# Joining the last two second-score steps of each run in the last two attention layers

## The diff under test

In L3 and L4 the last two units' second scores are made in one S piece, unit 4 in banks 2 and 3, unit 5 in banks 0 and 1. S8 is gone in all five plans. In the two B1 plans the n that stood between S6 and S8 or just behind S8 stand behind V2, each ahead of or behind a c that kept its place in the order of the c; the last W of these plans stands behind c9, where it stood ahead of it. No step is added or dropped but the S8.

The diff:

```diff
--- before.py
+++ after.py
@@ -69,7 +69,7 @@
 class Attn:
 
 
-    def __init__(self, name, scale, rel=0, pad=False, causal=False, merge=False):
+    def __init__(self, name, scale, rel=0, pad=False, causal=False, merge=False, tail=False):
         self.name, self.scale, self.rel, self.pad, self.causal = name, scale, rel, pad, causal
         self.dense = not rel
         self.rows_of = (0, 0, 1) if self.dense else (0, 1, 2)
@@ -89,6 +89,8 @@
             firsts = [[k, k + 1] for k in range(0, 2 + early, 2)] + [[k] for k in range(2 + early, n)]
             seconds = [[]] * (2 + early // 2) + [[k] for k in range(n - 2 - early)]
             seconds += [[k, k + 1] for k in range(n - 2 - early, n, 2)]
+        if tail:
+            seconds = [[]] * lag + [[k] for k in range(n - 2)] + [[n - 2, n - 1]]
         firsts += [[] for _ in range(len(seconds) - len(firsts))]
         self.tokens = list(zip(firsts, seconds))
         held = [[]] + [units[1:] for units in firsts]
@@ -101,8 +103,8 @@
 L0 = Attn("l0", HD ** -0.5, rel=WS, pad=True, merge=True)
 L1 = Attn("l1", HD ** -0.5, rel=HH, merge=True)
 L2 = Attn("l2", HD ** -0.5, causal=True, merge=True)
-L3 = Attn("l3", D ** -0.5)
-L4 = Attn("l4", HD ** -0.5)
+L3 = Attn("l3", D ** -0.5, tail=True)
+L4 = Attn("l4", HD ** -0.5, tail=True)
 
 
 LAYERS = L0, L1, L2, L3
@@ -117,11 +119,11 @@
 WITH_A2 = "ScScTWScTWcScWSVWcTWcScScVcV"
 WITH_A3_L2 = "ScScTWScTWcScnWSVWcTWcnScnSnVnVnnnnnn"
 WITH_A3_L0 = "ScScScWTcnScnWScSccnTWSnSnVnSnSnTnSnSSVnV"
-PLAIN = "SnSnWTSnWSWTSWSVTSWSVSWV"
-WITH_B1_NEXT = "nSncSncTSncnWnScWTScSVTcSncSVScnVcnWcc"
-WITH_B1_HIDDEN = "nScnhSchTSchWhScWTScSVTcSncWSVScnVcnWcc"
-WITH_B2_HIDDEN = "SchShTShcWhScTScSVTScSVScV"
-WITH_B2_NEXT = "ScnSnTSncWnScTScSVTScSVScV"
+PLAIN = "SnSnWTSnWSWTSWSVTSWSVWV"
+WITH_B1_NEXT = "nSncSncTSncnWnScWTScSVTcScSVcVncncnWc"
+WITH_B1_HIDDEN = "nScnhSchTSchWhScWTScSVTcScWSVcVncncnWc"
+WITH_B2_HIDDEN = "SchShTShcWhScTScSVTScSVcV"
+WITH_B2_NEXT = "ScnSnTSncWnScTScSVTScSVcV"
 FIRST_HOPS = 6
 ROWS_A = 8
 TILE_ORDER = "ccPcMcMcMcMcMcM" + "rM" * 7 + "M" * (TILES - 15) + "nnMM"
```

## The program it belongs to

```
dots = einsum('bhid,bhjd->bhij', q, k) * scale
attn = softmax(dots, axis=-1)
out  = einsum('bhij,bhjd->bhid', attn, v)
```

```
gate, idx = top_k(swapaxes(softmax(x @ w_router.T), 1, 2), 128)
xg = rows of layernorm(x) that an expert chose, cut to its channels
q, k, v = xg @ w1.T (last 576 columns);  x_mlp = gelu(xg @ w1.T) (first 768)
out = x + combine(y2 @ w2.T)
```

## The kernel as it stood

| what | value |
|---|---|
| time, median of 3 runs | 1790.08 us (1780.48 to 1795.63) |
| profiled execution, its own time | 1777.15 us |
| span of the profiled execution | 1775.3 us |
| mean granted TensorE clock | 0.95 |
| busy: PE, DVE, ACT, POOL | 90%, 43%, 31%, 9% |
| phase B in the span | from about 1238 us to the end |

### Its profile

How to read it: one execution, slowest core, us unless ns; L and a number is a source line. 1 busy time by engine, 2 the same in 40 slices (tenths; PEclk the granted TensorE clock), 3 DMA queues, 4 the chain that set the end, 5 groups by cost and what they waited for, 6 DMA issues and landing times.

```text
span 1775.3 us, 33627 instructions
## 1 busy us (share of the span) xinstructions
PE 1599.5 (90%) x14458; PEld 1230.6 (69%) x14458; DVE 770.2 (43%) x1918; ACT 542.0 (31%) x828; POOL 152.9 (9%) x189
## 2 busy tenths in 40 slices
PE   6889998899998899998899989998899899899898
PEld 5667766677766677766677669996566567667566
DVE  4243444334444323444324443323664554564553
ACT  1233232243232233232233232112343344343332
POOL 1000000000001000000012110102020020000000
PEclk9899999999999889999889998999999899899999
DMA  9400000000000000000000044762000000000000
GB/s 308 188 1 1 1 1 1 1 2 1 1 1 1 1 1 1 1 1 1 1 7 22 14 130 122 224 181 88 1 19 1 10 12 8 10 1 1 10 1 10
DMA packets 28694, 61.72 MB, mean 35 GB/s; under 512 B 4473, under 2 KB 20828, under 8 KB 26915
## 3 DMA queue, kind: packets, MB, share of 16 engines
q1 hardware_dynamic: 19860, 49.45, 8.7%
q0 software_dynamic: 3072, 6.30, 1.1%
q10 hardware_dynamic: 5616, 3.84, 0.7%
HBM read 37.74 MB, written 21.82 MB: 34 GB/s over the span
## 4 chain that ended last, share of the span: by engine, by line
PE 76%; DVE 15%; ACT 5%; issue 2%; DMA 1%; SPq 0%; POOL 0%; ACTq 0%; DVEq 0%; POOLq 0%
PE ps L542 65%; DVE neg L1670 6%; PE ps L770 3%; ACT ring L1162 2%; PE ps L659 2%; PE ps L717 1%; DVE neg L1668 1%; PE ps L614 1%; PE ps L985 1%; PE ps L573 1%; DVE moms L1733 1%; PE ps L602 1%; DVE qm L1683 1%; DVE neg L1667 1%; DVE att L1579 1%
## 5 line engine op out<-in xcount | busy, mean ns | idle before, releaser
L1162 ACT ACTIVATE ring<-ps 128x1024 f32<-128x1024 f32 (+1 forms) x240 | 232.9, 981 | 425.6 <-PE ps L542 351.1
L1670 DVE TENSOR_REDUCE neg<-ps 128x4 f32<-128x1024 f32 x192 | 234.6, 1225 | 243.5 <-PE ps L542 243.5
L542 PE MATMUL ps<-kz,qt 32*128 32x256 f32 x1152 | 168.0, 417 | 45.9 <-DVE negp L1662 22.6
L542 PE MATMUL ps<-qm,kz 32*128 32x256 f32 x1152 | 168.6, 428 | 4.4 <-ACT pkp L1162 2.4
L542 PEld LDWEIGHTS ps<-kz,qt 32*128 32x128 f32 x1152 | 94.2, 193 | 85.3 <-DVE neg L1670 32.0
L542 PE MATMUL ps<-ident 128*128 128x256 f32 x380 | 123.4, 412 | 10.3 <-DMA lw<-in_lw 9.7
L1441 POOL TENSOR_TENSOR rstds<-ves,nhalf 128x2 f32<-128x2 f32 x56 | 39.4, 703 | 1079.6 <-DVE ves L1740 1079.6
L542 PE MATMUL ps<-rw,relt 32*128 32x256 f32 (+1 forms) x864 | 126.4, 396 | 0.7 <-ACT xt L1205 0.7
L542 PE MATMUL ps<-xt,lw 97*128 97x256 f32 x416 | 107.4, 407 | 4.3 <-ACT xp L1248 1.8
L542 PEld LDWEIGHTS ps<-qm,kz 32*128 32x128 f32 x1152 | 94.1, 199 | 23.7 <-issue 12.5
L542 PE MATMUL ps<-ring,v 128*32 128x256 f32 (+1 forms) x1536 | 104.1, 382 | 3.3 <-ACT ring L1162 3.3
(11 more groups left out here) (285 smaller groups left out, 2746.2 us busy)
## 6 DMA issues: line engine op xcount, KB each, us to landing
rw<-in_moe SPq DMA_DIRECT2D x39, 384.0 KB, 3.7
rows_by_expert<-late SPq DMA_DIRECT2D x8, 1536.0 KB, 20.9
rw<-rows_by_expert SPq DMA_DIRECT2D x39, 96.0 KB, 3.0
rows_by_expert<-zone ACTq DMA_DIRECT2D x39, 96.0 KB, 3.6
lw<-in_moe SPq DMA_DIRECT2D x1, 1920.0 KB, 7.4
out<-xall SPq DMA_DIRECT2D x4, 384.0 KB, 2.6
lw<-in_lw SPq DMA_DIRECT2D x2, 720.0 KB
fc<-in_fc SPq DMA_DIRECT2D x2, 576.0 KB
```

Source lines behind the costliest of these rows:

```text
L542: return pe.matmul(o, w, m, start=start, stop=stop)
L1162: act.activation(dst, src, ACT.Exp).then_inc(*q.adds("exp_done"))
L1670: ins = dve.tensor_reduce(at, ps[:, b:b + 2, :].rearrange("p j (f k) -> p j f k", f=2), AX.X, ALU.max, negate=True)
```

## Forecast, written ahead of the run

PE was taken to bound the eight PLAIN and B2 runs, a DVE chain to run beside it in the B1 runs. -10.0 + 1.1 + 3 us took 1777.15 to 1771, on the median's scale 1784 us; range 1772 to 1797.

## On the chip

The edit saved 0.61% of the run time.

The changed kernel takes 1771.01 us (median of 20 executions, 1755.84 to 1790.23), the kernel before 1780.61 us (median of 20, 1773.21 to 1802.7). The ratio is 0.9939, with a 95% interval from 0.9909 to 0.9968: 0.6% faster, clear of 1 and well under 2%. All ratios here leave out the slow executions, those more than 1.5% above the fastest of the same kernel. The sign and the place of the gain were right; the scale of the number and its clock term were not.

What follows compares the result with a forecast made beforehand.

Steps and rivals of the forecast that it cites:

- The joined S7: Second scores of units 4 and 5 in one piece take 1.07 us, bounds 1.07 and 2.12.
- The estimate of 1.38 us: Joined S7 if two row tiles overlap only partly, 4/3.07 of 1.06 us; the gain would shrink by 2.5 us.
- Rival C: In S7 the two units don't run side by side: no change, 1790 us; chance 0.07.
- PLAIN and the B2 runs: Eight PE-bound runs: c5, or V2 in PLAIN, about 1.25 us earlier each, -10.0 us together.
- The B1 runs: Eight runs with a DVE chain beside PE: saved PE time nearly all spent waiting, together +1.1 us.
- the W behind c9: In all eight B1 runs, W moved behind c9 delays the values of c10: +0.25 us a run, bounds 0 and +0.43.
- the queries ahead of c9: In WITH_B1_HIDDEN, 1.90 us of queries between c8 and c9 put c9 0.03 us later.
- The sum at an unchanged clock: All 16 runs: -10.0 us plus +1.1 us, together -8.9 us.
- The clock: Drops to 1.2 GHz in 3 or 4 of five free B1 tails, 0.8 us each: +3 us.
- Rival B: New waits ahead of S7 and c7 in eight B1 runs cost clock: +17 us, 1807; chance 0.10 of ending slower.
- The scale: Profiled execution's forecast 1771 us raised to 1784, as the median of runs shown lay 12.9 us above that execution.

Runs made afterwards that it cites:

- f3: The changed kernel, but the joined S7 issues both parts of unit 4, then both of unit 5; ratio 0.9975 to the kernel before.
- f1: Against the kernel before, S7 joined only in PLAIN and the B2 plans, B1 plans left as they were; ratio 0.9889.
- f2: Against the kernel before, joined S7 with moved n and W only in the eight B1 runs; ratio 1.0028.
- h3: Second sample of the kernel with the change only in the B1 runs, on another chip, against the kernel before; ratio 0.9995.
- g1: The changed kernel itself once more, against the kernel before on one chip; ratio 0.9911.
- h2: The changed kernel, a third sample, on another chip, against the kernel before; ratio 0.9902.
- B2 half: Against the kernel before, S7 joined only in PLAIN and the B2 plans; four samples, 36 executions, mean 1765.1 us against 1783.5.
- B1 half: Against the kernel before, joined S7, moved n and W only in the B1 runs; two samples, 24 executions, mean 1786.0 us against 1783.5.
- h4: The changed kernel with W, matmuls nobody reads, in the B1 runs' waits, cut to their length; ratio 0.9859 to the kernel before, median 1758.35 us.
- i1: Second sample of the changed kernel with W cut to the B1 runs' waits; ratio 0.9899 to the kernel before, median 1759.77 us.
- i2: The B1 half alone with the same W in its waits; ratio 0.9966 to the kernel before.

## Review

### Why the prediction was wrong, and where it was right

**The joined S7: right.** Forecast 1.07 us, measured 1.07 (V1 less S7). The estimate of 1.38 us, worked out from the Trainium skill, "TensorE: Matmul & The Clock Gate", section "Measured speedup vs the span model", is not what this kernel shows. Rival C falls, by all joined pieces and by f3.

**PLAIN and the B2 runs: right.** Forecast -10.0 us; f1's kernel is 9.7 +- 0.4 us below the kernel before at full clock. S7 to V2 is 3.57 us as worked out, and the exponents stay covered. In PLAIN V2 does wait for them, 0.39 us, and starts at S7 + 3.16, a little ahead of the 3.27 worked out.

**The B1 runs: right in mechanism, the cost a little too high.** PE's 1.06 us went into the waits ahead of S7 and ahead of c7, 1.22 and 1.05 us in WITH_B1_NEXT, 0.59 and 1.05 in WITH_B1_HIDDEN, where forecast. Forecast +1.1 us, measured +0.8 +- 0.6 at full clock (f2, h3); the lengths of single runs, 0.02 to 0.07 us longer, give 0.2 to 0.6. The term of the sum that was mis-sized is the W behind c9: c9 to the next S0 is 5.20 us before, and 5.29 (WITH_B1_HIDDEN) and 5.35 (WITH_B1_NEXT) after, so it costs 0.09 to 0.15 and not 0.25 us. In WITH_B1_HIDDEN the queries ahead of c9 take 1.72 us from start to start and not 1.90.

The sum at an unchanged clock, forecast -8.9 us, is -8.6 +- 0.4 (1704.8 to 1696.2).

**The clock: a step that failed.** I had +3 us, for drops of 0.8 us in 3 or 4 of the five B1 tails that were free of them. In the three profiled executions of the changed kernel (after, g1, h2) these tails all read a clock of 1.00: 0 of 15 has a drop. The three tails that had one before hold 13.6, 3.4 and 13.6 us at 1.2 GHz, 10.2 before. So the term was +3 where the tails show 0. It leaned on a misread row: I wrote that PE had waited only 0.5 us at a time ahead of these drops. In the same runs it waits 0.94 and 0.95 us ahead of T2, in the second turn, whose tail has a drop, and in the first, whose tail has none. PE's timeline of the kernel before, WITH_B1_NEXT, first and second turn, T2:

```profile
1273.50 0.44 PE L659 MATMUL ps<-ident,neg 128*128 128x128 f32 x2 [0.95 <-DVE neg L1670]
1410.33 0.44 PE L659 MATMUL ps<-ident,neg 128*128 128x128 f32 x2 [0.94 <-DVE neg L1670]
```

Over all executions the sign was wrong too, though not clear of noise: the change has 6.9 +- 4.4 us less at 1.2 GHz than the kernel before, worth -2.9 +- 1.8 us. The B2 half has 20.8 +- 4.3 us less, worth -8.7 us, and this I had not thought of. Why it has less stays open: the wait of 2.6 us ahead of S1 of WITH_B1_NEXT is as long as before, and no experiment took the eight joined pieces apart.

Whether the new waits of the B1 runs cost clock is not shown. For it: the change has 13.9 +- 5.0 us more at 1.2 GHz than the B2 half alone, 5.8 +- 2.1 us of time. Against it: the B1 half alone has only 4.1 +- 5.6 us more than the kernel before, 1.7 +- 2.3 us of time, and the traces put the 13.9 us ahead of the B1 runs and not into them. Rival B, 28 us for these waits, falls either way. What is shown is that matmuls in these waits go with less time at 1.2 GHz, twice (h4 and i1 against the change, i2 against the B1 half), of which the tails hold about 11 of 25 to 32 us in the profiled executions.

The Trainium skill, "TensorE: Matmul & The Clock Gate", section "A second HAM failure mode: psum-queue depth-cycling", tells of a kernel that pauses shortly between groups of matmuls, so often that the clock swings. These runs agree in part: with the pauses of 1.0 to 1.2 us filled the B1 tails hold 0 to 6.9 us at 1.2 GHz and not 3.4 to 34.2, but opening them put no drop into a free tail of the changed kernel.

**The scale: this made the number miss.** The step that failed is "on that scale I predict 1784". I put the forecast for the profiled execution, 1771 us, 12.9 us higher, because the median of three runs was. Those three were slow by chance: the kernel before has a median of 1780.6 us in its 20 executions, 9.5 us lower. That is the larger part of the 13 us between 1784 and 1771; the clock term, +3 against -2.9, is the next. With a standard deviation of about 10 us between like executions, three say little. The profiled execution had a clock of 0.950, that is 177.5 us at 1.2 GHz where the mean of 104 is 188.1; corrected by the slope of 0.418 it stands for a mean of 1781.6 us. From there the same sum gives 1775.7, and with the measured clock term 1770. The range, from 1772, was built around the wrong centre; its width for a kernel whose executions spread over 35 us would have done.

### What to carry to other kernels

A piece of TensorE work is worth its time only where TensorE is what the end waits for: look, run by run, whether another engine's chain ends later, and join, shorten or move work only there; here half of the edit did all of the good at full clock, and the kernels without the other half, or with its waits filled, had the lower means. Where TensorE waits for about 1 us, matmuls that nobody reads, cut to the length of the wait, are worth a try: here they gave 11.8 us on top of the 11.4 of the edit. Before a difference in clock is put down to an edit, look in the trace whether it lies where the edit is. And set a measured time beside its clock before comparing: with the time at 1.2 GHz taken out, a difference of 1 us could be read that executions 35 us apart hid.

### What the runs showed of the hardware

- Matmuls of 32 rows in all four row groups, into four banks, take 1.07 us for 16 records, in two row groups 1.06 us for 8, and the order of the groups makes next to no difference: 1.09 us when one unit's second part follows its first in the same groups (f3).
- The spread between like executions goes with the clock (correlation -0.97 over the 20 of the changed kernel). In the 20 of the changed kernel the time runs from 1755.84 us at a mean clock of 0.958 to 1790.23 at 0.940. A microsecond at 1.2 GHz costs 0.418 us; 0.5 would be the cost if all of it were TensorE work on the path to the end. That the rest lies beside waits for other engines is my reading, not tested.
- Where a drop falls and how long it lasts differs between executions of one kernel in like stretches: WITH_B1_NEXT of the second turn took 50.30, 44.44 and 45.62 us in three profiled executions of the change.
- Waits of 1.05 us (ahead of c7) and 0.59 to 1.22 us (ahead of S7), 3.2 us apart, were followed by a clock of 1.00 in all 15 tails named above. In WITH_B1_HIDDEN of the last turn both profiled executions of the B1 half have 6.9 us at 1.2 GHz in the tail (the run takes 40.69 us), and all three of the change have none (37.12 us), with the same plan and the same waits ahead: only the runs before it differ.
